# An interleaved attention loop: projections at other steps, and ring rows laid side by side

## The chip, the cores and the metric

The kernel runs on one core of a Trainium2 chip. The metric is the device time of one execution in microseconds (us); less is better. All times here come from the kernel before the change: from its timed runs, and from one profiled execution.

## What is computed

The reference takes x of four batches x 512 tokens x 256 features and applies four residual blocks: attention with 16 heads of 16 features, a feed-forward block with a Walsh-Hadamard transform, a gated memory block (a scan with decay), and the feed-forward block again. Each starts with a layer norm. Cut to the attention, which is all that the change touches:

```python
Q = (x @ Wq.T + bq).reshape(B, S, H, Hd).transpose(0, 2, 1, 3)
K = (x @ Wk.T + bk).reshape(B, S, H, Hd).transpose(0, 2, 1, 3)
V = (x @ Wv.T + bv).reshape(B, S, H, Hd).transpose(0, 2, 1, 3)
scores = jnp.einsum('bhqd,bhkd->bhqk', Q, K) / jnp.sqrt(jnp.float32(Hd))
attn = jax.nn.softmax(scores, axis=-1)
out = jnp.einsum('bhqk,bhkd->bhqd', attn, V)
return out @ Wo.T + bo
```

## The kernel before

**The loop.** After a short start (about 60 us) all attention runs in one loop of 128 steps, `K`, 32 for each batch `b`; `s` is the step within the batch. Every engine has its own copy of the loop, and they meet only at semaphores. A step works on one pair of heads and 128 keys. TensorE issues, for each half `h`, a pair of score matmuls (a pair runs side by side in two halves of the array): `score_kq(K, h)` gives transposed scores for the exponential, and `score_qk(K + 13, h)` gives scores of 13 steps later, of which only the row maximum is wanted. ScalarE takes two exponentials a step (line 631), VectorE two row maxima (line 752). In each odd step TensorE also multiplies probabilities with values (`weigh_values`, four matmuls seen as eight weight loads in the trace), between the pairs of the two halves.

**One bank for everything else.** PSUM has eight banks: three for each kind of score, one (`OB`) for the output of `weigh_values`, and one, `MB`, that all the rest shares, at the end of a step, behind both pairs. In batch `b` that is, in this order: two layer-norm transposes for the next batch (steps 0 and 2), the maxima's transpose (steps 5, 13, 21, 29, line 408), the Q and K projections of the next batch (`project_qk`, n = 0 to 3, each in two halves in neighbouring steps), the output projection of the batch before (`out_projection`, two halves, each again in two), and the V projection of the next batch (`project_v`, likewise). The lists `QK_AT`, `OUT_AT` and `V_AT` at lines 28 to 30 say at which steps they start. As they share a bank, TensorE waits ahead of each for the evacuation of the one before: `qk_f` (ScalarE's bias add of a Q/K part), `mt_ready` (ScalarE's copy of the transposed maxima), `x_done` (VectorE's `add_attention`), `v_copied`.

**From a projection to the ring.** A Q/K part n of the next batch goes: ScalarE adds the bias (`qk_evacuate`, step QK_AT[n] + 1, line 566), then rounds it to the high part `qh` (`qk_split`, step + 2); GpSimd subtracts to get the low part `ql` (`qk_lo_part`, step + 3, line 960); the SyncE queue, SP, copies them with DMAs to `ring` (`ring_load`, its place in SP's program is step + 2). A ring load is six DMAs of 128 KB: two for each of the three row groups of 16 features (high, high or low, low or high), one per half of the partitions. There are two buffers of `qh` and `ql`, so `qk_split(n)` waits for the ring load of n - 2.

**The maxima's way.** A group of eight steps needs the negated row maxima as two extra rows of `ring`. VectorE's maxima are split by GpSimd (`split_max`, steps 3, 11, 19, 27), transposed on TensorE (steps 5, 13, 21, 29), copied by ScalarE to `mT` (`max_evacuate`, same step), and moved by SP with two small DMAs (`max_rows`, line 195). `wait_kq` makes TensorE wait for these rows (`mrow_in`) at every eighth step, three steps after the transpose.

**The SP queue** runs in program order and waits in line. By step: maxima at 5, ring loads 0 and 1 at 8 and 11, maxima at 13, ring loads 2 and 3 at 16 and 19, maxima at 21 and 29. In batch 0, four DMAs of the memory block's weights (`layout`, line 203) stand at step 20, and in batch 3 two weight loads (line 200) at step 0.

**The output's way.** `OB` is transposed by VectorE (`transpose_out`, line 804) in step 2 of each group of eight, behind both row maxima of the step; `weigh_values` of the next step waits for that. Then a reciprocal (line 808) at step 3, GpSimd's division (`divide`, line 995) in the same step, and every second time `transpose_back` to `AOf` at step 5, whose high part ScalarE makes at steps 6 and 24 and whose low part GpSimd makes at 7 and 25. GpSimd adds the bias to V and places it (`place_values`) at steps 29 to 31 and step 2.

**After the loop** come the rest of the last batch's attention, four feed-forward chunks, four memory chunks and four feed-forward chunks, which the change does not touch.

Of the kernel before, what the change touches and what calls it, by code (L numbers as in the profile page):

```python
# [5 lines left out]
F32 = mybir.dt.float32  # L6
# [7 lines left out]
HEADS, HD = 16, 16  # L14
# [8 lines left out]
LEAD = 13  # L23
# [1 line left out]


LN_AT = (0, 2)
QK_AT = (6, 9, 14, 17)
OUT_AT = (19, 22)
V_AT = (25, 27)  # L30
MAX_AT = 5
NORM_AT = 24
STAT_AT = 12
PLACE_AT = 29

HALF = 64
KROWS, MROW = 3 * HD, 3 * HD
ROW_OF = ((0, 0, 1), (0, 1, 0))
LAG = 2
DMA = 16  # L40
EPS = 1e-5
# [6 lines left out]
def build(nc, x, wq, wk, wv, wo, bqk_d, bv, bo, mv_, mg, mq, bgq_d, mo, w1, w2, w3, ident_d, had_d, out):  # L48
    ctx = ExitStack()
    with ctx:  # L50
# [90 lines left out]

        def rows(qk, n_part, blk):

            return [slice(HALF * blk + i, HALF * blk + KROWS, 3) for i, p in enumerate(ROW_OF[qk]) if p == n_part]

        def by_half(v, raw):

# [8 lines left out]
        def _(sp):  # L156
# [21 lines left out]
            def ring_load(b, n):  # L178

                mt, qk = n // 2, n % 2  # L180
                for part, t, ready in ((0, qh, qk_hi), (1, ql, qk_lo)):
                    sp.wait_ge(ready, 4 * b + n + 1)
                    for blk in range(2):
                        for r in rows(qk, part, blk):
                            sp.dma_start(ring[r, b % 2, qk, 4 * mt:4 * mt + 4, :].bitcast(F32),  # L185
                                         t[HALF * blk:HALF * blk + HALF, n % 2, :].bitcast(F32))\
                                .then_inc(ring_in[n], DMA)

# [58 lines left out]
        def _(pe):  # L247
# [125 lines left out]
            for K in range(STEPS * BATCH):  # L373
                b, s = K // STEPS, K % STEPS
                for h in range(2):
                    wait_kq(K, h)
                    if K + LEAD < STEPS * BATCH:
                        wait_qk(K + LEAD, h)
                    score_kq(K, h)
                    if K + LEAD < STEPS * BATCH:  # L380
                        score_qk(K + LEAD, h)
                    if h == 0 and s % 2 and K >= 3:
                        weigh_values((K - 3) // 2)
                for dt in range(KD):
                    if s == LN_AT[dt]:

                        pe.wait_ge(xns_ready, b + 2)
                        if dt == 0:
                            pe.wait_ge(mt_ready, min(GROUPS * b + 1, LAST_GROUP))
                        else:  # L390
                            pe.wait_ge(x_f, 2 * (b + 1) + 1)
                        ln_transpose(dt, MB)
                if s % 8 == MAX_AT:
                    S = (K + LEAD) // 8 - 1
                    if S < LAST_GROUP:
                        pe.wait_ge(ml_done, S + 1)
                        pe.wait_ge(mt_ready, S)
                        if s // 8 == 0:
                            pe.wait_ge(x_f, 2 * (b + 2))
                        elif s // 8 == 1 and b < BATCH - 1:  # L400
                            pe.wait_ge(qk_f, 4 * (b + 1) + 2)
                        elif s // 8 == 2 and b:
                            pe.wait_ge(x_done, 2 * b - 1)
                        elif s // 8 == 2:
                            pe.wait_ge(qk_f, 4 * (b + 2))
                        elif s // 8 == 3 and b < BATCH - 1:
                            pe.wait_ge(v_copied, 2 * (b + 2))
                        nc.tensor.transpose(MB[0:32, 0:P], ms[:, :, :, :].rearrange("p a b k -> p (a b k)"),
                                            ident[:, :]).then_inc(mps_ready, 1)
                if b < BATCH - 1:  # L410
                    for n in range(4):
                        if s == QK_AT[n]:
                            if n == 0:
                                pe.wait_ge(x_hi, 2 * (b + 2))
                            if n % 2:
                                pe.wait_ge(qk_f, 4 * (b + 1) + n)
                            else:
                                pe.wait_ge(mt_ready, (K + LEAD) // 8)
                            project_qk(b + 1, n, range(3))
                        if s == QK_AT[n] + 1:  # L420
                            project_qk(b + 1, n, range(3, 6))
                    for half in range(2):
                        if s == V_AT[half]:
                            if half:
                                pe.wait_ge(v_copied, 2 * (b + 1) + 1)
                            elif b:
                                pe.wait_ge(x_done, 2 * b)
                            else:
                                pe.wait_ge(mt_ready, (K + LEAD) // 8)
                        if s in (V_AT[half], V_AT[half] + 1):  # L430
                            project_v(b + 1, half, s - V_AT[half])
                if b:
                    for half in range(2):
                        if s == OUT_AT[half]:
                            if half == 0:
                                pe.wait_ge(aol_done, 2 * b)
                                if b < BATCH - 1:
                                    pe.wait_ge(qk_f, 4 * (b + 2))
                                else:
                                    pe.wait_ge(mt_ready, (K + LEAD) // 8 - 1)  # L440
                            else:
                                pe.wait_ge(mt_ready, (K + LEAD) // 8)
                        if s in (OUT_AT[half], OUT_AT[half] + 1):
                            out_projection(half, s - OUT_AT[half])
            weigh_values(STEPS * BATCH // 2 - 1)
# [104 lines left out]
        def _(act):  # L550
# [71 lines left out]
            for K in range(STEPS * BATCH):  # L622
# [17 lines left out]
                if s == 6 and b:  # L640
                    act.wait_ge(aof_ready, 2 * b)
                    hi(AOh[:, 3, :], AOf[:, :]).then_inc(aoh_done, 1)
                if s == 24:
                    act.wait_ge(aof_ready, 2 * b + 1)
                    if b:
                        act.wait_ge(wo_ready, 2 * b)
                    hi(AOh[:, 2, :], AOf[:, :]).then_inc(aoh_done, 1)
# [63 lines left out]
        def _(dve):  # L711
# [117 lines left out]
            for K in range(STEPS * BATCH):  # L829
# [13 lines left out]
                if b:  # L843
                    if s == OUT_AT[0] + 1:
                        add_attention(b - 1, 0)
                    if s == OUT_AT[1] + 1:
                        add_attention(b - 1, 1)
                if b == 0 and s in (10, 14):
                    c = 2 + (s == 14)
# [100 lines left out]
        def _(pool):  # L950
# [86 lines left out]
            for K in range(STEPS * BATCH):  # L1037
# [7 lines left out]
                    divide(K // 8 - 1)  # L1045
                if s == 7 and b:
                    output_lo(2 * b)
                if s == 25:
                    output_lo(2 * b + 1)
                if s == 2 and b:  # L1050
                    place_values(b, GROUPS - 1)
                if b < BATCH - 1:
                    for n in range(4):
                        if s == QK_AT[n] + 3:
                            qk_lo_part(b + 1, n)
                    if PLACE_AT <= s < PLACE_AT + 3:
                        place_values(b + 1, s - PLACE_AT)
                if b == 0 and s in (11, 15):
                    c = 2 + (s == 15)
                    reciprocal_deviation(TT * c, TT, c + 1)  # L1060
# [54 lines left out]
```

## Time and profile before

| | us |
|---|---|
| timed runs, median (lowest to highest) of 3 | 645.49 (641.78 to 649.57) |
| the profiled execution's own time | 645.49 |
| its span, first to last instruction | 643.4 |
| outside the span | 2.1 |

The engines are PE (TensorE matmuls), PEld (TensorE weight loads, beside PE), DVE (VectorE), ACT (ScalarE), POOL (GpSimd) and SPq (SyncE's DMA queue). `L249` is line 249, the helper that records every matmul, so a matmul is told by its tiles: `PS<-ring` are scores, `PS<-PR,Vp` is `weigh_values`, `PS<-xTh,WAl` and the like a Q/K projection, `PS<-WAh,xTl` a V projection, `PS<-WOh,AOl` an output projection. Batches 0 to 3 start at about 51, 120.6, 181.8 and 243 us; batch 2 is read closely below, and its steps lie as those of batch 1.

### The profile page before, as it was taken

What the parts mean: (1) busy time and instruction counts of PE and PEld (TensorE: products, weight loads), DVE (VectorE), ACT (ScalarE), POOL (GpSimd) and SP (SyncE); (2) the same over time, 40 slices, a digit from 0 to 9 for tenths busy, and PEclk for the clock granted to TensorE, in tenths of its full rate; (3) what the DMA queues carried; (4) which work ended last, traced back from release to release, by engine and by line L of the source; (5) the groups of instructions that cost most, each with busy time, mean ns of one, the idle gap of its engine ahead of it and who ended that gap; (6) DMA issues with size and microseconds to landing.
All of it is one profiled execution on the core that took longest, in us unless ns stands there. A gap on an engine that the chain in (4) does not pass through costs nothing.

```text
span 643.4 us, 8775 instructions
## 1 busy us (share of the span) xinstructions
PE 583.5 (91%) x3240; PEld 399.5 (62%) x3240; DVE 386.4 (60%) x740; ACT 303.0 (47%) x543; POOL 157.6 (24%) x174
## 2 busy tenths in 40 slices
PE   2887986899989998788999999999999899999997
PEld 2533333334433442233788888888877788888886
DVE  5695884777878788841544445454888544445333
ACT  2315773777677667446333333334445342433331
POOL 1492221432153235602110010101333210100100
PEclk9956996999999999778999999999999999999999
DMA  6633232013102303000100000000000001010100
GB/s 211 163 115 132 83 109 75 2 51 108 43 2 85 114 3 133 0 2 2 66 1 1 0 2 1 2 0 1 2 1 1 1 0 34 1 34 0 34 1 33
DMA packets 17777, 26.51 MB, mean 41 GB/s; under 512 B 2440, under 2 KB 10632, under 8 KB 17352
## 3 DMA queue, kind: packets, MB, share of 16 engines
q1 hardware_dynamic: 16760, 25.18, 12.9%
q10 hardware_dynamic: 976, 0.79, 0.4%
q8 instruction: 26, 0.43, 0.3%
q14 instruction: 15, 0.12, 0.1%
HBM read 10.88 MB, written 5.24 MB: 25 GB/s over the span
## 4 chain that ended last, share of the span: by engine, by line
PE 65%; DVE 11%; issue 8%; POOL 4%; SPq 4%; ACT 4%; DMA 3%; DVEq 0%; POOLq 0%; ACTq 0%
PE PS L249 63%; DVE mxr L752 6%; SPq L185 3%; PE PS L260 2%; DMA ring<-mT 2%; POOL xTl L960 2%; DVE XNs L732 1%; DVE OT L804 1%; ACT xTh L552 1%; DMA X<-in_x 1%; POOL X L1006 1%; DVE PR L929 1%; POOL Vp L985 1%; ACT PR L631 1%; ACT PR L678 1%
## 5 line engine op out<-in xcount | busy, mean ns | idle before, releaser
L752 DVE TENSOR_REDUCE mxr<-PS 128x1 f32<-128x512 f32 x256 | 164.0, 681 | 56.0 <-PE PS L249 55.8
L249 PE MATMUL PS<-xTh,ring 128*128 128x512 f32 x608 | 193.0, 393 | 2.6 <-POOL xTl L960 2.6
L631 ACT ACTIVATE PR<-PS 128x512 f32<-128x512 f32 x256 | 142.4, 598 | 85.0 <-PE PS L249 84.1
L249 PE MATMUL PS<-ring 50*128 50x512 f32 (+1 forms) x512 | 123.4, 496 | 25.8 <-DMA ring<-mT 9.9
L249 PEld LDWEIGHTS PS<-xTh,ring 128*128 128x128 f32 x608 | 114.1, 189 | 27.0 <-POOL xTl L960 2.8
L249 PEld LDWEIGHTS PS<-ring 50*128 50x128 f32 (+1 forms) x512 | 52.0, 198 | 121.1 <-ACT PR L631 70.6
L249 PE MATMUL PS<-xTl,ring 128*128 128x512 f32 x304 | 114.3, 392 | 0.0
L884 DVE TENSOR_TENSOR PR<-PR,PS 128x512 f32<-128x512 f32 x64 | 43.8, 684 | 92.5 <-PE PS L249 89.7
L552 ACT ACTIVATE AOh<-PR 128x512 fp32r<-128x512 f32 x72 | 45.5, 632 | 108.2 <-DVE PR L884 96.2
L249 PE MATMUL PS<-PR,Vp 128*32 128x512 f32 x512 | 74.2, 653 | 12.3 <-DVE OT L804 11.6
L960 POOL TENSOR_TENSOR xTl<-xf,xTh 128x512 fp32r<-128x512 f32 x30 | 43.2, 1453 | 157.3 <-ACT xTh L552 157.3
L743 DVE TENSOR_TENSOR AOl<-PR,AOh 128x512 fp32r<-128x512 f32 x72 | 51.1, 709 | 50.3 <-ACT AOh L552 50.3
L663 ACT ACTIVATE PR<-PS 128x512 f32<-128x512 f32 x64 | 38.2, 596 | 77.5 <-PE PS L249 77.5
L249 PE MATMUL PS<-W2h,AOh 128*128 128x256 f32 x256 | 72.4, 283 | 0.0
L249 PE MATMUL PS<-W2l,AOh 128*128 128x256 f32 x256 | 72.4, 283 | 0.0
L249 PE MATMUL PS<-W2h,AOl 128*128 128x256 f32 x256 | 72.2, 282 | 0.0
L249 PEld LDWEIGHTS PS<-xTl,ring 128*128 128x128 f32 x304 | 57.2, 189 | 9.9
L249 PEld LDWEIGHTS PS<-W2h,AOl 128*128 128x128 f32 x256 | 48.9, 191 | 1.9
L249 PEld LDWEIGHTS PS<-W2l,AOh 128*128 128x128 f32 x256 | 48.9, 191 | 1.9
L249 PEld LDWEIGHTS PS<-W2h,AOh 128*128 128x128 f32 x256 | 49.0, 191 | 0.0
L953 POOL TENSOR_TENSOR veps<-mom,eps 128x4 f32<-128x4 f32 x16 | 3.5, 218 | 120.1 <-DVE mom L722 120.1
L260 PE MATMUL PS<-ident,XNs 128*128 128x128 f32 x128 | 19.7, 296 | 12.2 <-DVE XNs L732 12.2
(93 smaller groups left out, 577.1 us busy)
## 6 DMA issues: line engine op xcount, KB each, us to landing
ring<-qh SPq DMA_DIRECT2D x64, 128.0 KB, 3.2
ring<-ql SPq DMA_DIRECT2D x32, 128.0 KB, 3.2
ring<-weight_scratch SPq DMA_DIRECT2D x3, 1024.0 KB, 4.9
X<-in_x SPq DMA_DIRECT2D x4, 512.0 KB, 4.7
weight_scratch<-in_w SPq DMA_DIRECT2D x2, 1024.0 KB, 6.6
out<-X SPq DMA_DIRECT2D x4, 512.0 KB, 2.9
PR<-in_w SPq DMA_DIRECT2D x1, 1024.0 KB, 8.4
ring<-mT SPq DMA_DIRECT2D x32, 8.0 KB
```

The costliest lines, as they stand in the source:

```text
L185: sp.dma_start(ring[r, b % 2, qk, 4 * mt:4 * mt + 4, :].bitcast(F32), t[HALF * blk:HALF * blk + HALF, n % 2, :].bitcast(F32))\
L249: return nc.tensor.matmul(dst, lhsT, rhs, start=start, stop=stop, skip_group_check=True)
L260: last = nc.tensor.transpose(bank[:, t * P:(t + 1) * P], XNs[:, t, dt * P:(dt + 1) * P], ident[:, :])
L552: return nc.scalar.activation(dst, src, ACT.Copy, scale=scale)
L631: nc.scalar.activation(PR[:, j % 8, :], PS[:, KQ0 + j % 3, :], ACT.Exp, scale=HD ** -0.5)\
L663: nc.scalar.activation(PR[:, f % 2, :], PS[:, f % 2, :], ACT.Silu).then_inc(sg_done, 1)
L678: nc.scalar.activation(dst, bank, ACT.Sigmoid, bias=bias).then_inc(done, 1)
L732: return nc.vector.tensor_scalar(XNs[:, t, :], X[:, x_tile, :], mom[:, column:column + 1, 0], rstd[:, column:column + 1], ALU.subtract, AL ...
L743: return nc.vector.tensor_tensor(dst, src, h.bitcast(F32), ALU.subtract)
L752: nc.vector.tensor_reduce(mxr[:, S % 2, blk, TT * p + t:TT * p + t + 1], PS[:, QK0 + i % 3, :], AX.X, ALU.max, negate=True).then_inc(max_d ...
L884: nc.vector.tensor_tensor(PR[:, 2 + f % 2, :], PR[:, f % 2, :], PS[:, 2 + f % 2, :], ALU.mult)\
L960: return nc.gpsimd.tensor_tensor(dst, src, h.bitcast(F32), ALU.subtract)
```

## The change

The places of the Q, K, V and output projections move to earlier steps, with some of the work that hangs on them. The waits for `MB` follow the new order. The 16 rows of a row group in `ring` lie in neighbouring partitions, where they were interleaved with a stride of three partitions. The matmuls contract over the same rows.

```diff
-QK_AT = (6, 9, 14, 17)
-OUT_AT = (19, 22)
-V_AT = (25, 27)
+QK_AT = (5, 8, 10, 14)
+OUT_AT = (16, 18)
+V_AT = (22, 25)
...
-PLACE_AT = 29
+PLACE_AT = 25
...
-ROW_OF = ((0, 0, 1), (0, 1, 0))
+ROW_OF = ((0, 1, 0), (1, 0, 1))
...
-            return [slice(HALF * blk + i, HALF * blk + KROWS, 3) for i, p in enumerate(ROW_OF[qk]) if p == n_part]
+            return [HALF * blk + HD * i for i, p in enumerate(ROW_OF[0] if qk == KI else (0, 0, 1)) if p == n_part]
...
-                            sp.dma_start(ring[r, b % 2, qk, 4 * mt:4 * mt + 4, :].bitcast(F32),
+                            sp.dma_start(ring[r:r + HD, b % 2, qk, 4 * mt:4 * mt + 4, :].bitcast(F32),
...
                         pe.wait_ge(ml_done, S + 1)
-                        pe.wait_ge(mt_ready, S)
                         if s // 8 == 0:
                             pe.wait_ge(x_f, 2 * (b + 2))
                         elif s // 8 == 1 and b < BATCH - 1:
-                            pe.wait_ge(qk_f, 4 * (b + 1) + 2)
+                            pe.wait_ge(qk_f, 4 * (b + 1) + 3)
                         elif s // 8 == 2 and b:
-                            pe.wait_ge(x_done, 2 * b - 1)
-                        elif s // 8 == 2:
-                            pe.wait_ge(qk_f, 4 * (b + 2))
+                            pe.wait_ge(x_done, 2 * b)
...
                             if n == 0:
                                 pe.wait_ge(x_hi, 2 * (b + 2))
-                            if n % 2:
+                                pe.wait_ge(mt_ready, (K + LEAD) // 8)
+                            elif n == 3:
+                                pe.wait_ge(mt_ready, (K + LEAD - 1) // 8)
+                            else:
                                 pe.wait_ge(qk_f, 4 * (b + 1) + n)
-                            else:
-                                pe.wait_ge(mt_ready, (K + LEAD) // 8)
...
-                            if half:
+                            if half == 0:
+                                pe.wait_ge(mt_ready, (K + LEAD - 1) // 8)
+                            else:
                                 pe.wait_ge(v_copied, 2 * (b + 1) + 1)
-                            elif b:
-                                pe.wait_ge(x_done, 2 * b)
-                            else:
-                                pe.wait_ge(mt_ready, (K + LEAD) // 8)
...
                             else:
-                                pe.wait_ge(mt_ready, (K + LEAD) // 8)
+                                pe.wait_ge(x_done, 2 * b - 1)
...
-                if s == 24:
+                if s == 22:
                     act.wait_ge(aof_ready, 2 * b + 1)
...
-                    if s == OUT_AT[1] + 1:
+                    if s == OUT_AT[1] + 2:
                         add_attention(b - 1, 1)
...
-                if s == 25:
+                if s == 23:
                     output_lo(2 * b + 1)
...
-                    if PLACE_AT <= s < PLACE_AT + 3:
-                        place_values(b + 1, s - PLACE_AT)
+                    if PLACE_AT + 2 <= s < PLACE_AT + 5:
+                        place_values(b + 1, s - PLACE_AT - 2)
```

By step, SP's queue then has: maxima at 5, ring loads 0, 1 and 2 at 7, 10 and 12, maxima at 13, ring load 3 at 16, maxima at 21 and 29. GpSimd's low parts stand at steps 8, 11, 13 and 17 (before: 9, 12, 17 and 20), behind the division where they share a step.

## Rows read from the trace of the kernel before

**Rows 1.** The page: busy time of TensorE; the chain that ended last, by line.

```profile
PE 583.5 (91%) x3240; PEld 399.5 (62%) x3240; DVE 386.4 (60%) x740; ACT 303.0 (47%) x543; POOL 157.6 (24%) x174
...
PE PS L249 63%; DVE mxr L752 6%; SPq L185 3%; PE PS L260 2%; DMA ring<-mT 2%; POOL xTl L960 2%; DVE XNs L732 1%; DVE OT L804 1%; ACT xTh L552 1%; DMA X<-in_x 1%; POOL X L1006 1%; DVE PR L929 1%; POOL Vp L985 1%; ACT PR L631 1%; ACT PR L678 1%
```

**Rows 2.** Stretches: length, busy us (instructions) per engine, granted clock, DMA share, GB/s.

```profile
121.00:182.00 61.00, 56.13 (x342) 24.66 (x340) 47.40 (x80) 43.70 (x84) 19.40 (x25) 1.00 0.18 54
...
243.00:306.00 63.00, 51.96 (x269) 19.44 (x273) 34.41 (x59) 37.94 (x74) 22.10 (x24) 0.86 0.09 35
```

**Rows 3.** Waits of TensorE in batch 1: total us, times, longest.

```profile
PE PS L249 <- DVE OT L804: 3.0, 4, 1.2
...
PE PS L249 <- DMA ring<-mT: 1.4, 3, 0.6
```

**Rows 4.** Timeline of PE, batch 2: start, us, what, [idle before <- releaser].

```profile
202.57 1.06 PE L249 MATMUL PS<-PR,Vp 128*32 128x512 f32 x8 [0.57 <-DVE OT L804]
...
204.97 0.50 PE L249 MATMUL PS<-ring 50*128 50x512 f32 x2 [0.43 <-DVE mxr L752]
...
206.83 0.28 PE L408 MATMUL PS<-ident,ms 128*32 128x128 f32 x1
...
207.73 0.72 PE L249 MATMUL PS<-xTh,WAl 128*128 128x512 f32 x2
...
208.62 0.49 PE L249 MATMUL PS<-ring 50*128 50x512 f32 x2
...
211.73 0.97 PE L249 MATMUL PS<-ring 50*128 50x512 f32 x6 [0.31 <-DMA ring<-mT]
```

**Rows 5.** Timeline of ACT, batch 2.

```profile
192.56 0.25 ACT L552 ACTIVATE mT<-PS 32x128 f32<-32x128 f32 x1
...
196.84 0.69 ACT L566 ACTIVATE qf<-PS,bqk 128x512 f32<-128x512 f32 x1 [0.30 <-PE PS L249]
```

**Rows 6.** Timeline of POOL, batch 2.

```profile
205.07 0.62 POOL L995 TENSOR_TENSOR OTn<-OT,rec 128x256 f32<-128x256 f32 x1 [2.70 <-DVE rec L808]
...
205.65 1.28 POOL L960 TENSOR_TENSOR ql<-qf,qh 128x512 fp32r<-128x512 f32 x1
```

**Rows 7.** Timeline of SP's queue, batch 2.

```profile
205.24 2.47 SPq L185 DMA_DIRECT2D ring<-qh  x4
...
207.75 1.25 SPq L185 DMA_DIRECT2D ring<-ql  x2
...
209.04 1.36 SPq L195 DMA_DIRECT2D ring<-mT  x2
```

**Rows 8.** Timelines of PE and of SP's queue, batch 0.

```profile
102.58 1.65 PE L249 MATMUL PS<-ring 50*128 50x512 f32 x6 [6.29 <-DMA ring<-mT]
...
98.62 1.39 SPq L195 DMA_DIRECT2D ring<-mT  x2
```

**Rows 9.** Stretches as in rows 2; the clock is the last but two.

```profile
278.05:281.47 3.42, 1.88 (x12) 0.50 (x10) 2.40 (x5) 1.67 (x4) 1.04 (x3) 1.00 0.00 0
...
281.47:288.29 6.82, 6.82 (x24) 3.54 (x24) 1.31 (x2) 2.28 (x4) 0.00 (x0) 0.50 0.01 2
...
100.56:110.80 10.24, 8.22 (x32) 4.50 (x32) 4.83 (x9) 3.77 (x7) 1.47 (x2) 0.50 0.12 42
...
124.45:127.87 3.42, 2.19 (x16) 0.86 (x16) 2.52 (x5) 2.46 (x5) 1.96 (x2) 1.00 0.01 2
```

**Rows 10.** Timeline of PE, batch 3.

```profile
280.34 1.07 PE L249 MATMUL PS<-PR,Vp 128*32 128x512 f32 x8 [1.54 <-DVE OT L804]
...
286.57 1.89 PE L249 MATMUL PS<-PR,Vp 128*32 128x512 f32 x8
```

**Rows 11.** Lines 185 and 200: ns min/median/max of an issue; landing of line 185.

```profile
L185 SPq DMA_DIRECT2D ring<-qh x64: 545/597/1032, 17.5 to 222.1; - x64
...
DMA to landing us min/median/max: 2.5/3.2/4.1
...
L200 SPq DMA_DIRECT2D ring<-weight_scratch x3: 326/355/430, 242.4 to 305.0; - x3
```

## The prediction

> **What bounds the kernel now.** I read the page first. TensorE is busy for 583.5 of 643.4 us, and the chain that ended last runs 63% on its matmuls; SP's ring loads (line 185, 3%) and the maxima's DMAs (2%) also stand on it [rows 1]. So matmul work is not to be shortened by a reordering, and what counts is each place where TensorE waits, and the clock it runs at. The stretches say where there is room: batch 1 is 61.0 us, with 56.1 of matmul, at full clock; batch 3 has 52.0 in 63 us, at 0.86 [rows 2]. The waits of TensorE in batch 1 come to some 5 us: 3.0 for VectorE's transpose of the output (four times), 1.4 for the maxima's rows (three times) [rows 3]. The timelines give the rest. In batch 0 stands one wait of 6.29 us for the maxima's DMAs, which SP issued at 98.62 behind ring load 3 and four weight DMAs [rows 8]. Last, the clock: it is at half (0.50) from 100.56 to 110.80, behind that wait, and from 281.47 to 288.29, behind a stretch of 3.42 us with 1.88 of matmul; a stretch with 2.19 of 3.42 was followed by no fall [rows 9]. A `weigh_values` takes 1.07 us of TensorE at full clock and 1.89 at half [rows 10].
>
> **Part 1: projections moved.** No matmul is added or removed. Half a Q/K part takes 0.89 us (207.73 to 208.62) [rows 4], and so does half an output or V part, within a few hundredths. Each costs the same at its new place; what changes is which waits it fills. Three sorts of wait change in every batch:
>
> - Step 5: the first Q projection now comes right behind the maxima's transpose, and waits for ScalarE's copy of it. In batch 2 that copy ends at 192.56 + 0.25 = 192.81 [rows 5], and TensorE would be there at about 192.4: +0.4. At least 0, at most 1.0 (the copy behind a late exponential of 0.6).
> - Step 10: the third part waits for the bias add of the second, 0.7 us [rows 5], with two pairs (0.67) in between: about 0.2. It costs nothing, since the next `weigh_values` waited 0.57 for VectorE anyway [rows 4]. If that cover were gone it would cost its 0.2.
> - Step 13: the wait of 0.43 for a row maximum [rows 4] goes, because half a projection (0.89) now stands ahead of it, and the same wait comes up at step 28, where V has left: 0.
>
> Of the four waits of 0.6 to 1.2 for VectorE's transpose [rows 3], those of steps 11, 19 and 27 keep half a part in front of them in batches 1 and 2. In batch 0 step 18 has none left: that wait grows from 0.6 to about 1.7, +1.1.
>
> **Part 2: what SP's queue now has ahead of step 13's maxima.** This is the term that decides. Before, ring load 1 (steps 11, 205.24 to 209.00) was ahead of the maxima's DMAs at 209.04, and TensorE already waited 0.31 for them at step 16, at 211.73 [rows 4, 7]. Now ring load 2 is ahead too, another six DMAs at 0.64 each. Followed through batch 2:
>
> - `weigh_values` of step 11 starts at 202.57 [rows 4]. It moves by 0.4 (step 5) and by the 0.89 of work now ahead of it: 203.9.
> - GpSimd's low part of Q/K part 1 stands behind the division, which hangs on that step: it ended at 205.65 + 1.28 = 206.93 [rows 6], so 4.36 behind `weigh_values`. Now 208.2. SP waits for it, then issues its two DMAs (1.3): 209.5.
> - Ring load 2, whose parts are ready by then: 6 x 0.64 = 3.8, to 213.4. Then the maxima's two DMAs; the second started 0.70 behind the first, and TensorE went on 2.0 behind that (209.74 to 211.73) [rows 4, 7]: 216.1.
> - TensorE took 211.73 - 0.31 - 202.57 = 8.85 from that `weigh_values` to step 16. Now without the 0.43, with one more half part (0.89) and a short wait of 0.3 for the copy at step 14: from 203.9 to 213.5.
>
> So it stands still for 2.6 us at step 16, where it waited 0.31. Against before, step 16 is 216.1 - 211.7 = 4.4 later, of which 1.8 is Q/K part 3, done earlier: +2.6, and with step 28's 0.4 a batch is 3.0 longer. Bounds: 1.0, if low part 1 didn't hold SP (then 1.7 less), and 4.5, if TensorE finds the maxima's landing late by another 1.5. Batches 1 and 2 together +6.0. Batch 0, where the same wait was longer before, +2.3.
>
> **Part 3: what SP no longer has ahead of step 21's maxima.** Ring load 3 stands at step 16, not 19. In batch 0 the four weight DMAs are then issued before ScalarE has copied the maxima, and the wait of 6.29 [rows 8] goes: TensorE needs some 4 us from that transpose to step 24, the copy and the two DMAs 3.5. I take -6.3 (at least 5, if the weight DMAs still fill the engines when the maxima's come). With it goes the half clock of 100.56 to 110.80, in which 8.2 us of matmul ran [rows 9]: at full clock 4.1 less at most, 2.7 taken, as part of it was the pace of VectorE. Batch 0 in sum: 2.3 - 6.3 - 2.7 + 1.1 + 0.4 = -5.2.
>
> **Part 4: batch 3.** It has no ring loads, only the output projection, four times 0.89, now at steps 16 to 19. Half a part comes in front of the wait of 1.54 at step 19 [rows 10] and fills 0.9 of it. The stretch before 281.47 is then not the idle one that it was, and the fall to half clock, in which 6.82 us of matmul ran [rows 9], doesn't come: -3.4. What is late next are the maxima's rows at step 24, with nothing left to fill the way there: +1.1. Sum -3.2, between -5 and 0.
>
> **Part 5: clock.** The new waits of 2.6 are of the kind behind which the clock fell. I expect the fall in three batches, each 6.8 us at half, 3.4 lost at most, 2.7 in batches 1 and 2, 1.8 in batch 0 (whose VectorE sets the pace there). With a chance of 0.8 each: +6.0.
>
> **Part 6: rows side by side.** The number and size of the DMAs stay. An issue takes 0.60 us, and a landing 3.2 [rows 11], and SP's 0.64 spacing, not the engines, sets the pace. I take 0. Bounds: the issue falls to 0.36, that of line 200, whose target is whole neighbouring partitions [rows 11]; or each DMA keeps the queue for twice the spacing. On this the Trainium skill has a rule, in SBUF — State Buffer, section "Door 1: The DMA port swizzle": a DMA's rate goes by how many of 16 ports its partitions reach, and 16 neighbouring partitions reach 4, where a stride of three reaches 8. By its port rate (an estimate from that page) 128 KB would take 1.2 us instead of 0.6, about twice the spacing. This trace shows landings of 2.5 to 4.1 with a median of 3.2, so at 8 ports no backlog.
>
> **Sum.** -5.2 + 6.0 - 3.2 + 6.0 = +3.6 on the profiled execution's 645.5, which is also the median of the timed runs: 649. A measurement of this kernel can tell about 1%, 6.5 us, from no change.
>
> **The rivals.**
>
> - *The waits come, the clock holds.* All as above without part 5: 645.5 - 2.4 = 643. For it: batches 1 and 2 never fell, with waits up to 1.2. Against: a wait of 1.54 and its neighbours were enough in batch 3. Chance 0.25.
> - *The ring loads queue up (slower).* The DMA engines take longer for a DMA with neighbouring target rows than SP takes to issue the next. At twice the spacing, the maxima's DMAs of step 13 land behind 18 DMAs x 1.28 = 23 us from ring load 0's start at about 198.5, plus latency: 224, and the stall at step 16 is 10.7 instead of 2.6. It decides from where a DMA occupies the engines for more than 0.64 us. Three batches x 8.1 on top of 649: 673. For it: three loads nearly back to back leave no time to recover. Against: no landing in the trace grows along a load. Chance 0.13.
> - *Issues get cheaper (faster).* At 0.36 an issue, 18 DMAs end 4.5 us sooner. The low part of part 1 still gates, but the new waits of 2.6 (and the clock falls behind them) go: batch 0 -5.2 - 2.3 - 0.6, batches 1 and 2 +0.1 each, batch 3 -3.2: 634. Against: the maxima's DMAs of 8 KB take as long to issue as those of 128 KB (1.36 for two) [rows 7]. Chance 0.12.
> - The forecast itself: 0.50, with its own range 645 to 654.
>
> Faster by over 1% is the third rival and a little of the first: 0.13. Slower by over 1% is the second and a third of the forecast: 0.30. Within 1%: 0.57. The range leaves out the second rival and a part of the third: 637 to 658.
>
> **What would show it.** In batches 1 and 2, TensorE idle 2 to 3 us at step 16 until `DMA ring<-mT`, SP's queue full from step 7 to there, and a half clock behind it. In batch 0 no wait over 1 us at step 24. In batch 3 the output projections at full clock. Landings of line 185 still about 3.2. Wrong are parts 2 and 5 if step 16 waits under 1 us; part 6 if the issues or landings of line 185 move; part 3 if batch 0 keeps a wait of several us.

## The result and the profile after

| | before | after |
|---|---|---|
| median (lowest to highest), us | 647.1 (641.78 to 649.57) | 671.54 (669.97 to 678.2) |
| span of the profiled execution, us | 643.4 | 674.4 |

The change makes the kernel slower: the ratio of the times is 1.0409, with a 95% interval of 1.031 to 1.0509, over four runs of each. The forecast was 649, with a range of 637 to 658; the case that came is the second rival, priced at 673. Ratios, here and below, are of means and leave out executions that ran longer at a lower granted clock than the others of their kernel; the medians have them all.

The page of the kernel after. Read it against [rows 1]: the busy time of TensorE, with the same 3240 matmuls, is up by 15 us (583.5 to 598.4), so part of the loss is clock and the rest is idle time. In the chain that ended last, `DMA ring<-mT` (the maxima's way into the ring) and `DMA ring<-ql` are up. The landings of the ring loads, 3.2 in [rows 11], are now 4.9 and 5.4.

```profile
PE 598.4 (89%) x3240; PEld 406.4 (60%) x3240; DVE 389.3 (58%) x740; ACT 303.2 (45%) x543; POOL 157.3 (23%) x174
...
q1 hardware_dynamic: 16760, 25.18, 20.5%
...
PE PS L249 68%; DVE mxr L748 6%; SPq L185 3%; DMA ring<-mT 3%; PE PS L260 2%; DVE XNs L728 1%; DMA ring<-ql 1%; DVE OT L800 1%; DMA X<-in_x 1%; DVE PR L925 1%; SPq L195 1%; ACT xTh L548 1%; ACT PR L674 1%; DVE ring L823 1%; ACT xf L548 1%
...
ring<-qh SPq DMA_DIRECT2D x64, 128.0 KB, 4.9
ring<-ql SPq DMA_DIRECT2D x32, 128.0 KB, 5.4
```

The line of DMA queue q1 matters most. The page of before has the same packets and MB for it:

```profile
q1 hardware_dynamic: 16760, 25.18, 12.9%
```

There they keep the 16 DMA engines for 12.9% of 643.4 us, which is 83 us, and here for 20.5% of 674.4, which is 138. Of the DMAs themselves the change touches only the target partitions of the 96 ring DMAs, and e1 and e2 below bear this out; 55 us over 96 DMAs is 0.58 us more for each.

Waits of TensorE over the whole span (total us, times, longest):

```profile
PE PS L249 <- DMA ring<-mT: 21.2, 7, 6.3
...
PE PS L249 <- DVE OT L800: 10.1, 12, 1.8
PE PS L249 <- DVE mxr L748: 9.5, 12, 3.4
PE PS L249 <- DVE qf L783: 5.7, 1, 5.7
```

Before, the first of these came to 9.9 us. Now it has three waits of over 6 us, one in each of batches 0 to 2, and the last line is one wait of 5.7 in the start, behind the first ring loads (1.6 before).

Stretches of the kernel after, from each batch's first exponential to the next (columns as in [rows 2]):

```profile
57.70:136.10 78.40, 67.35 (x312) 27.28 (x308) 47.80 (x93) 43.35 (x83) 19.17 (x26) 0.74 0.41 81
136.10:207.70 71.60, 60.84 (x342) 27.26 (x340) 47.67 (x80) 43.73 (x85) 19.37 (x25) 0.90 0.35 46
207.70:279.30 71.60, 60.84 (x342) 27.31 (x340) 49.03 (x89) 43.64 (x84) 20.55 (x27) 0.90 0.36 46
279.30:337.50 58.20, 48.97 (x265) 18.04 (x261) 34.31 (x58) 37.46 (x73) 22.13 (x24) 0.88 0.10 37
```

Batch 1 takes 71.6 us where it took 61.0 in [rows 2]. Its matmuls take 60.84 instead of 56.13 (4.7 more, at a granted clock of 0.90 instead of 1.00), and what is left, TensorE idle, is 10.8 instead of 4.9 (5.9 more). That sum is 10.6.

Batch 2 in the kernel after, timelines of PE, of POOL and of SP's queue. They answer to [rows 4], [rows 6] and [rows 7]:

```profile
229.31 1.07 PE L249 MATMUL PS<-PR,Vp 128*32 128x512 f32 x8 [0.39 <-DVE OT L800]
...
238.14 0.62 PE L249 MATMUL PS<-xTl,WAh 128*128 128x512 f32 x2
244.91 1.22 PE L249 MATMUL PS<-ring 50*128 50x512 f32 x4 [6.14 <-DMA ring<-mT]
...
248.36 1.93 PE L249 MATMUL PS<-PR,Vp 128*32 128x512 f32 x8
```

```profile
232.39 1.28 POOL L956 TENSOR_TENSOR ql<-qf,qh 128x512 fp32r<-128x512 f32 x1
```

```profile
223.81 2.51 SPq L185 DMA_DIRECT2D ring<-qh  x4
226.36 1.24 SPq L185 DMA_DIRECT2D ring<-ql  x2
229.00 2.83 SPq L185 DMA_DIRECT2D ring<-qh  x4
233.70 1.19 SPq L185 DMA_DIRECT2D ring<-ql  x2
234.94 2.61 SPq L185 DMA_DIRECT2D ring<-qh  x4
237.59 1.23 SPq L185 DMA_DIRECT2D ring<-ql  x2
238.87 1.34 SPq L195 DMA_DIRECT2D ring<-mT  x2
```

Up to SP's last line this is the schedule that the prediction worked out. The low part ends at 232.39 + 1.28 = 233.67, 4.36 behind the `weigh_values` of step 11 (forecast 4.36); the maxima's DMAs are issued 9.56 behind it (forecast 213.4 - 203.9 = 9.5). What follows is not. TensorE goes on 6.0 us behind the start of that pair, where it took 2.7 in [rows 4, 7] (209.04 to 211.73). So it stands for 6.14, not 2.6, and the difference of about 3.4 was spent while the maxima's rows were on their way, behind the ring loads in the DMA engines.

How the landings grow along one load shows in two windows of line 185 in the kernel after, the first DMA of ring load 0 in batch 2, and the fifth and sixth (issue to landing):

```profile
DMA to landing us min/median/max: 3.4/3.4/3.4
...
DMA to landing us min/median/max: 5.0/5.2/5.4
```

The six land after 3.37, 3.81, 4.21, 4.62, 5.01 and 5.40 us: 0.41 more each, though SP issues one in 0.64. So each keeps the engines for 0.64 + 0.41 = 1.05 us. Before, the six of that load landed after 3.01, 3.06, 3.36, 3.27, 3.12 and 3.05: no growth. With 1.05 a DMA and the 3.4 - 1.05 = 2.35 that are latency, 18 of them from 223.81 are in by 223.8 + 18.9 + 2.35 = 245.1, and TensorE went on at 244.91. In the DMA view of this stretch (225 to 240 us; packets, MB, share of 16 engines) the queue is full throughout:

```profile
q1 hardware_dynamic: 1190, 1.97, 103.7%
```

Last, what the clock did behind the wait (stretches, columns as in [rows 9]):

```profile
237.89:241.30 3.41, 0.88 (x3) 0.40 (x3) 1.02 (x2) 1.28 (x2) 0.00 (x0) 1.00 1.10 130
241.30:254.95 13.65, 10.04 (x38) 5.75 (x38) 5.21 (x13) 3.88 (x7) 2.65 (x4) 0.50 0.58 76
```

For 13.65 us TensorE has 1.2 GHz instead of 2.4; a `weigh_values` takes 1.93 there. The forecast had 6.8.

### The profile page after: what moved, and what is told of

Read it like the earlier page. It is cut to its first block, busy times and chain, and to the rows that moved or that the text cites. A ratio compares the mean times of both kernels' runs of the same rounds, so it can differ in the third digit from the quotient of the medians.

```text
span 674.4 us, 8773 instructions
## 1 busy us (share of the span) xinstructions
PE 598.4 (89%) x3240; PEld 406.4 (60%) x3240; DVE 389.3 (58%) x740; ACT 303.2 (45%) x543; POOL 157.3 (23%) x174
## 3 DMA queue, kind: packets, MB, share of 16 engines
q1 hardware_dynamic: 16760, 25.18, 20.5%
## 4 chain that ended last, share of the span: by engine, by line
PE 71%; DVE 12%; DMA 5%; SPq 4%; issue 3%; ACT 3%; POOL 2%; DVEq 0%; ACTq 0%; POOLq 0%
PE PS L249 68%; DVE mxr L748 6%; SPq L185 3%; DMA ring<-mT 3%; PE PS L260 2%; DVE XNs L728 1%; DMA ring<-ql 1%; DVE OT L800 1%; DMA X<-in_x 1%; DVE PR L925 1%; SPq L195 1%; ACT xTh L548 1%; ACT PR L674 1%; DVE ring L823 1%; ACT xf L548 1%
## 5 line engine op out<-in xcount | busy, mean ns | idle before, releaser
L249 PE MATMUL PS<-ring 48*128 48x512 f32 (+1 forms) x512 | 130.1, 529 | 41.2 <-DMA ring<-mT 21.2
L249 PEld LDWEIGHTS PS<-ring 50*128 50x128 f32 (+1 forms) x512 | 56.0, 213 | 142.3 <-ACT PR L627 67.0
L880 DVE TENSOR_TENSOR PR<-PR,PS 128x512 f32<-128x512 f32 x64 | 43.8, 684 | 92.0 <-PE PS L249 89.2
L249 PE MATMUL PS<-PR,Vp 128*32 128x512 f32 x512 | 77.9, 683 | 10.8 <-DVE OT L800 10.1
```

Of the source, the lines that this page charges most:

```text
L249: return nc.tensor.matmul(dst, lhsT, rhs, start=start, stop=stop, skip_group_check=True)
L880: nc.vector.tensor_tensor(PR[:, 2 + f % 2, :], PR[:, f % 2, :], PS[:, 2 + f % 2, :], ALU.mult)\
```

## The experiments

**The theory** was made from the traces: with neighbouring rows the ring DMAs take 1.05 us each and queue up, and the maxima's DMAs pay for it only because ring load 2 now stands ahead of them in SP's queue. **The rivals**: the new places of the projections alone do it, by the order in the queue and the clock, and the rows are a bystander; or the rows alone do it, whatever the order. The medians are of 4 to 12 timed runs of each, and a ratio is against 13 to 19 runs of the kernel before on the same chip (e1 to e4 on one, e5 to e8 on another, e9 on a third), whose medians were 646.6, 649.9 and 650.9.

The table has, for the profiled execution of each, the us from its start to the first exponential, then the length of batches 0, 1 and 2, and all the rest; then the median of the timed runs, and the ratio to before with its 95% interval. Of e4 only batches 1 and 2 are given, which ran at full clock.

| kernel | start | b 0 | b 1 | b 2 | rest | median | ratio |
|---|---|---|---|---|---|---|---|
| before | 51.8 | 69.4 | 61.2 | 61.2 | 399.9 | 647.1 | 1 |
| after | 57.7 | 78.4 | 71.5 | 71.7 | 395.1 | 671.54 | 1.0409 [1.031, 1.0509] |
| e1 rows alone | 57.8 | 71.1 | 64.7 | 67.3 | 397.2 | 664.72 | 1.0273 [1.0169, 1.0377] |
| e2 places alone | 54.7 | 70.6 | 66.8 | 68.2 | 395.0 | 654.68 | 1.0147 [1.0073, 1.0221] |
| e3 after, load 2 behind | 57.7 | 66.2 | 63.3 | 63.2 | 394.0 | 646.58 | 1.0016 [0.9977, 1.0055] |
| e4 before, stride two | | | 61.2 | 61.2 | | 648.36 | 1.0049 [1.001, 1.0089] |
| e5 places, load 2 behind | 54.6 | 65.8 | 62.1 | 62.1 | 394.2 | 640.06 | 0.9828 [0.9749, 0.9907] |
| e6 before, weights later | 54.6 | 66.0 | 61.2 | 61.2 | 404.4 | 647.22 | 0.997 [0.9941, 0.9999] |
| e7 parts at 6, 9, 11, 14 | 51.9 | 64.8 | 61.6 | 61.6 | 397.1 | 636.19 | 0.9784 [0.9721, 0.9848] |
| e8 e7 and stride two | 54.7 | 63.9 | 61.6 | 61.6 | 393.9 | 637.36 | 0.9807 [0.975, 0.9865] |
| e9 places, low part first | 54.7 | 65.1 | 65.2 | 65.3 | 394.8 | 648.13 | 1.0029 [0.9973, 1.0084] |

**The rows alone, on the kernel before.**

```diff
-            return [slice(HALF * blk + i, HALF * blk + KROWS, 3) for i, p in enumerate(ROW_OF[qk]) if p == n_part]
+            return [slice(HALF * blk + HD * i, HALF * blk + HD * (i + 1)) for i, p in enumerate(ROW_OF[qk]) if p == n_part]
```

> The kernel before, with the rows of a row group in neighbouring partitions, all else as before. Theory 1, each ring-load DMA now keeps the DMA queue for about 1.04 us while SP issues one every 0.64 us: landings of line 185 grow by about 0.4 us from each DMA of a load to the next, as in the changed kernel (3.4 to 5.4 us); the loop's first exponential comes about 6 us later (57.8 instead of 51.8), each of batches 0 to 2 is 2 to 4 us longer, since step 13's maxima land behind one backlog of about 2 us, and the time is 658 to 665. Theory 2, the earlier places of the projections make the loss and the rows matter only by what queues behind them: landings grow, but the time stays within 1% of before, 641 to 652.

Measured: 664.72 against 646.62, 18.1 us more. Landings of line 185, TensorE's waits for the maxima in the whole span, and the one at step 16 of batch 2:

```profile
DMA to landing us min/median/max: 3.3/4.8/9.5
```

```profile
PE PS L249 <- DMA ring<-mT: 18.4, 10, 6.5
...
225.20 1.65 PE L249 MATMUL PS<-ring 50*128 50x512 f32 x6 [2.68 <-DMA ring<-mT]
```

With the projections at their old places, two ring loads ahead of the maxima are enough for the 3.1 us from the second pair of step 15 to step 16 to become 5.4 in batch 1 and 5.5 in batch 2. So the rows cost by themselves, and by the ratios about two thirds of what the whole change costs. The rival that has them as a bystander is out. But part of the theory is hurt too: there is no ring load 2 ahead of step 13's maxima here, and the rows still cost 6.0 in the start and 1.7, 3.5 and 6.1 in the batches.

**The places alone, rows at stride three.**

```diff
-            return [HALF * blk + HD * i for i, p in enumerate(ROW_OF[0] if qk == KI else (0, 0, 1)) if p == n_part]
+            return [slice(HALF * blk + i, HALF * blk + KROWS, 3) for i, p in enumerate(ROW_OF[0] if qk == KI else (0, 0, 1)) if p == n_part]
...
-                            sp.dma_start(ring[r:r + HD, b % 2, qk, 4 * mt:4 * mt + 4, :].bitcast(F32),
+                            sp.dma_start(ring[r, b % 2, qk, 4 * mt:4 * mt + 4, :].bitcast(F32),
```

> The changed kernel, with the row groups interleaved at a stride of three as before. Theory 1 (rows are the main loss): as the prediction's sum without the backlog, 645 to 654; landings of 3.0 to 3.4 us, the first exponential at 51.8, TensorE idle 2 to 3 us at step 16 of batches 1 and 2, no wait over 1 us at step 24 of batch 0. Theory 2 (places are the main loss): 660 to 672, with 4 us and more of idle time at step 16.

Measured: 654.68, 8.1 us more than before, and 8.1 + 18.1 = 26.2 for the two halves of a change that costs 24.4 in one. Landings of line 185 are as before the change:

```profile
DMA to landing us min/median/max: 2.5/3.1/3.6
```

TensorE at step 16 of batch 2, and behind it, and SP's pair for the maxima:

```profile
225.96 1.22 PE L249 MATMUL PS<-ring 50*128 50x512 f32 x4 [2.75 <-DMA ring<-mT]
...
229.41 1.93 PE L249 MATMUL PS<-PR,Vp 128*32 128x512 f32 x8
```

```profile
223.24 1.36 SPq L195 DMA_DIRECT2D ring<-mT  x2
```

The wait is 2.75 (forecast 2.6), TensorE goes on 2.7 behind the start of that pair as it did before, and the clock is at half behind it (a `weigh_values` of 1.93). The half clock lasts 6.8 us in batch 1 and 10.2 in batch 2. This kernel is what the prediction worked out with its part 6 at nothing. The time is just over the 645 to 654 that was expected, and the start is 54.7 where 51.8 was.

**After, with ring load 2 one step later in SP's program**, so behind the maxima of step 13 and not ahead of them.

```diff
-                            if s == QK_AT[n] + 2:
+                            if s == QK_AT[n] + 2 + (n == 2):
```

> The changed kernel with one edit: in SP's program ring load 2 stands behind the maxima's DMAs of step 13, not ahead of them. Theory 1, SP's order and the backlog of 12 to 18 DMAs make the stall of 6 us at step 16: now only loads 0 and 1 are ahead, the stall falls to 1 to 3 us, the half clock behind it is shorter or gone, and the time is 645 to 658; the 6 us of the start stay. Theory 2, the stall comes from the late low part of part 1 on GpSimd and stays over 4 us: 665 to 672.

Measured: 646.58, ratio 1.0016. One position in a queue takes back all that can be told from the kernel before, with the slow DMAs still in it. Landings, and TensorE's waits for the maxima:

```profile
DMA to landing us min/median/max: 3.4/5.0/9.5
```

```profile
PE PS L249 <- DMA ring<-mT: 6.1, 8, 1.4
```

The landings are those of the kernel after, but little waits for them: at step 16 of batches 1 and 2 TensorE stands for 1.36 and 1.26 us, with no fall of the clock behind. The start stays at 57.7, since the first 12 DMAs are all waited for. Batches 1 and 2 are 2.1 and 2.0 us longer than before. This takes from the second rival, the rows whatever the order, all but the start and these 2. Why e1, which also has two ring loads ahead, loses more shows in batch 2: TensorE goes on as long behind the start of the maxima's pair in both (5.0 us here, 219.52 - 214.52; 5.1 in e1, 225.20 - 220.12), but here SP starts that pair 0.9 us ahead of step 15's second score pair and in e1 0.4 behind it, for ring loads 0 and 1 stand one step earlier. From step 15's second score pair to step 16 it takes 4.2 in batch 1 and 4.1 in batch 2, where e1 has 5.4 and 5.5. That the earlier ring loads are the reason was not tried by itself.

**Before, with two of three row groups at a stride of two.** The third group's rows are neighbours here.

```diff
-            return [slice(HALF * blk + i, HALF * blk + KROWS, 3) for i, p in enumerate(ROW_OF[qk]) if p == n_part]
+            return [slice(HALF * blk + (i, i, 2 * HD)[i], HALF * blk + (2 * HD, 2 * HD, 3 * HD)[i], (2, 2, 1)[i]) for i, p in enumerate(ROW_OF[qk]) if p == n_part]
```

> The kernel before, with two of the three row groups interleaved at a stride of two (partitions 0, 2, ... 30 and 1, 3, ... 31 of a half) and the third in 16 neighbouring partitions (32 to 47). Theory 1, a DMA's rate goes by how far its 16 target partitions are spread, and a spread of 31 is enough: only DMAs to the third group keep the queue longer than 0.64 us, the last landing of a Q load rises only in its low parts, landings stay under 4.2 us, and the time is within 1% of before, 641 to 652. Theory 2, it takes the stride of three, or any overlap of target regions slows it: landings grow by 0.3 us and more at every DMA, as with neighbouring rows, and the time is over 655.

Measured: 648.36, ratio 1.0049. Of ring load 0 in batch 2 the first DMA (stride two), then the fifth and sixth (the third group):

```profile
DMA to landing us min/median/max: 2.6/2.6/2.6
...
DMA to landing us min/median/max: 3.4/3.4/3.5
```

So it is the spread of the target partitions that decides, not a plain order of the rows or the form of the slice: 2.6 at a stride of two, 3.0 at three, 3.4 side by side, each for a DMA that finds no backlog. The faster landings gain nothing, since SP's 0.64 was the pace already.

**e2 with ring load 2 behind the maxima**, the edit of e3.

> Rows interleaved at a stride of three, the new places of the projections, and in SP's program ring load 2 behind the maxima's DMAs of step 13. Theory 1 (the wait of 2.7 us at step 16 and the half clock behind it are all that the new places cost): the wait is under 0.6 us, batches 1 and 2 are 60 to 62.5 us from first exponential to first exponential, batch 0 is 62 to 66, and the time is 634 to 643, faster than before. Theory 2 (the new places cost by themselves, at steps 5, 10 and 28): batches 1 and 2 over 63 us, time 645 to 652.

Measured: 640.06, ratio 0.9828: faster than before, and 1.9% faster than e3, which differs by the rows alone: in the profiles 3.1 in the start and 0.4, 1.1 and 1.0 in batches 0 to 2. So the rows are not free in the right order either; they are only much cheaper. TensorE no longer waits for the maxima at step 16 of batches 0 to 2, the longest wait for them in the whole span (in batch 3) is 0.8, and batches 1 and 2 take 62.1, at full clock:

```profile
PE PS L249 <- DMA ring<-mT: 2.5, 4, 0.8
```

**Before, with the four weight DMAs of batch 0 two steps later**, behind the maxima of step 21.

```diff
-                    if b == 0 and s == 20:
+                    if b == 0 and s == 22:
```

> The kernel before, with the four weight DMAs of the memory block behind the maxima's DMAs of step 21, not ahead of them. Theory 1 (the wait of 6.3 us at step 24 of batch 0 and the half clock behind it are SP's order): that wait under 1 us, batch 0 is 61 to 64 us instead of 69.4, time 636 to 642. Theory 2 (another wait takes its place, for ring load 3 still stands ahead): a wait of 2 to 4 us stays, time 641 to 646.

Measured: 647.22, ratio 0.997: the wait is that of theory 2, and the time is over both ranges. TensorE and SP's queue in batch 0:

```profile
101.12 0.98 PE L249 MATMUL PS<-ring 50*128 50x512 f32 x6 [2.36 <-DMA ring<-mT]
102.03 1.41 PE L249 MATMUL PS<-PR,Vp 128*32 128x512 f32 x8
```

```profile
94.29 2.46 SPq L185 DMA_DIRECT2D ring<-qh  x4
96.80 1.58 SPq L185 DMA_DIRECT2D ring<-ql  x2
98.43 1.34 SPq L195 DMA_DIRECT2D ring<-mT  x2
```

The wait at step 24 is down from 6.29 [rows 8] to 2.36 and not gone: ring load 3, which stands at step 19, is still ahead of the maxima. And 2.36 was enough for the clock, at half for 10.2 us from 102.6. Batch 0 is 3.4 shorter, but all behind batch 2 is 4.5 longer in this profile, with half clock for 27.3 us of batch 3 where before has three falls of 6.8; no edit reaches there. So the weight DMAs were some 3.9 us of that wait and ring load 3 the rest. The places of the change put ring load 3 earlier, and there (e2) no wait is left at step 24.

**e2 with QK_AT = (6, 9, 11, 14).** The first three parts are one step later than in the change (the first two where they were before). Ring load 2 then falls to step 13, behind the maxima, by itself.

```diff
-QK_AT = (5, 8, 10, 14)
+QK_AT = (6, 9, 11, 14)
```

> As the run with stride three and the new places, but Q/K parts at steps 6, 9, 11 and 14 instead of 5, 8, 10 and 14. SP's program then has ring load 2 at step 13 behind the maxima by itself, and the first part waits for the copied maxima a step later. Theory 1: no wait of 0.4 at step 5, none over 0.6 at step 16, batches 1 and 2 of 60 to 62 us, time 633 to 642. Theory 2 (three ring loads close together cost by themselves, whatever their order): over 645.

Measured: 636.19, ratio 0.9784 with an interval of 0.9721 to 0.9848. It beats both kernels, before by 13.7 us by the medians (the two profiled executions are 6.4 apart). Batches 1 and 2, and SP's queue at step 13:

```profile
116.70:178.30 61.60, 56.55 (x342) 24.85 (x340) 47.44 (x80) 43.96 (x84) 19.40 (x25) 1.00 0.18 53
178.30:239.90 61.60, 56.54 (x342) 24.82 (x340) 48.86 (x89) 43.96 (x84) 20.59 (x27) 1.00 0.18 54
```

```profile
205.16 1.37 SPq L195 DMA_DIRECT2D ring<-mT  x2
206.58 2.53 SPq L185 DMA_DIRECT2D ring<-qh  x4
```

The maxima go first, the clock stays at 1.00, and the matmuls take within 0.5 what they took in [rows 2]; these batches are no shorter than before (61.6 for 61.2). The gain is elsewhere: batch 0 is 4.5 shorter than before, and all behind batch 2 is 2.8 shorter.

**e7 with the rows of e4.**

> The same parts at 6, 9, 11 and 14, with the row groups at a stride of two, two and one. If the spread of the target partitions matters only where DMAs queue ahead of something that TensorE waits for, this is the same as the stride of three within 0.5%, 633 to 643; if the slower DMAs to the third group still push the maxima, step 16 waits 1 us longer and the time is 640 to 650.

Measured: 637.36, ratio 0.9807: the same as e7. At a stride of three SP's spacing is the pace already, and a landing of 2.6 instead of 3.0 buys nothing.

**e2 with GpSimd's low part of Q/K part 1 ahead of its division.** This tests the step of part 2 by which that low part holds SP up.

```diff
                 if s % 8 == 3 and (K + 5) // 8 < LAST_GROUP:
                     split_max((K + 5) // 8)
+                if s == 11 and b < BATCH - 1:
+                    qk_lo_part(b + 1, 1)
...
-                        if s == QK_AT[n] + 3:
+                        if s == QK_AT[n] + 3 and n != 1:
```

> The run with the new places and the stride of three, with one edit: on GpSimd the low part of Q/K part 1 stands ahead of the division of step 11, not behind it. Theory 1, as part 2 of the prediction has it: SP waited about 2.2 us for that low part, so its queue is free that much sooner, the wait at step 16 of batches 1 and 2 falls from 2.7 to 0.3 to 1.2 us, the clock holds behind it, and the time is 640 to 648. Theory 2, what TensorE waits for at step 16 is the number of DMAs queued (18), not the late low part: the wait stays over 2 us and the time at 651 to 657.

Measured: 648.13, ratio 1.0029, where e2 has 1.0147. The wait falls from 2.71 and 2.75 only to 1.69 and 1.83, between what the two theories had. SP's queue in batch 2:

```profile
208.77 1.25 SPq L185 DMA_DIRECT2D ring<-ql  x2
211.20 2.60 SPq L185 DMA_DIRECT2D ring<-qh  x4
...
215.12 1.36 SPq L195 DMA_DIRECT2D ring<-mT  x2
```

The low part's two DMAs are no longer late, but SP stands again from 210.02 to 211.20, for the high part of part 2, which ScalarE ends at 211.17. A second producer was right behind the first, which part 2 did not have. The half clock behind the wait lasts 3.4 us instead of 6.8 and 10.2. Batches 1 and 2 are 1.7 and 2.9 shorter than in e2, batch 0 5.5.

## Why the prediction was wrong

The step that failed is part 6, "Rows side by side", at the sentence "I take 0". It held two bounds, and what happened is near its upper one.

- **Part 6.** Taken at 0; e1 measures 18.1 us by itself. The number of DMAs and the 0.60 of an issue stayed (0.597 in the trace after), but a DMA kept the engines for 1.05 us, over the 0.64 of the spacing. The argument against was that no landing before grew along a load; that holds only for the rows of before, and says nothing of how near the engines were to their limit. What would have told stood in the trace. In the stretch of before from 199 to 211 us the 12 DMAs of ring loads 0 and 1 kept the engines for 44.7% of 12 us, so 0.45 us each against a spacing of 0.64, and twice that would be 0.9, over the spacing:

```profile
q1 hardware_dynamic: 978, 1.58, 44.7%
```

- **The rule that I set beside it.** The trace shows 1.05 us for a 128 KB DMA into 16 neighbouring partitions and no more than 0.64 with a stride of three. The Trainium skill, in SBUF — State Buffer, section "Door 1: The DMA port swizzle", counts ports: 4 for the first, 8 for the second, and the estimate from it was 1.2. The direction is right and the size is 0.15 off.
- **The second rival, 673.** Its mechanism and its point ("more than 0.64 us") are what the chip did. That its price came within 2 us was luck, as misses cancel. It took 1.28 a DMA and a stall of 10.7 (its own terms, 224 - 213.5, give 10.5); the stall is 6.1. On the other side it had nothing for the start, where the last of 12 DMAs lands after 7.88 us instead of 3.44 and the first exponential comes 3 to 6 us later, nothing for the longer fall of the clock, and it stood on a base of 649 where e2 has 654.7.
- **Part 2, the order of the queue.** Right: 2.75 and 2.7 in e2 for 2.6, the maxima issued 9.5 behind `weigh_values` of step 11, as forecast. That ring load 2 ahead of the maxima makes the wait is shown by e5 and e7, which move it and lose the wait. That low part 1 is what holds SP is half of it: e9 takes it away and 1.83 of 2.75 stay, for the next part's high part. The lower bound of 1.0 could not be reached that way.
- **Part 5, the clock.** The fall came behind each of the new waits, in e2 for 6.8 us in batch 1 and 10.2 in batch 2, for 6.8 forecast. Batches 1 and 2 of e2 are 5.7 and 7.0 longer than before, for 3.0 + 2.7 = 5.7 forecast. The term of this step that was too small is the length of the fall: in the kernel after, behind waits of 6.1, it is 13.65. (Its own sum is slightly off: 0.8 x (2.7 + 2.7 + 1.8) is 5.8, not 6.0.)
- **Part 3, batch 0.** The wait of 6.29 at step 24 is gone in e2 and after, as forecast. But the batch did not get shorter: in e2 it is 1.2 longer where -5.2 + 1.8, so -3.4, was forecast. A wait of 3.53 stands at step 16 instead, 2.9 more than before, for 2.3 forecast, and the half clock behind it lasts 20.5 us there, from 89.2. Of this I had 1.8 us. Where that order is right, in e5 and e7, batch 0 is 3.6 and 4.5 shorter than before.
- **Part 4, batch 3.** From its first exponential to its last the batch is 3.4 shorter in the kernel after and in e2, for -3.2 forecast. The fall at the output projections is gone, as forecast; they run at full clock, as in the first line below, at step 19, whose wait was 1.54 in [rows 10]. But two terms were missing, and cancel in part: the fall behind a wait of 1.76 for VectorE's transpose, at 265.17 in before (1.75 in both changed kernels), lasts 13.65 us in them where it lasted 6.8, and a third fall of before, in the second line, doesn't come:

```profile
319.56 1.07 PE L249 MATMUL PS<-PR,Vp 128*32 128x512 f32 x8 [0.52 <-DVE OT L800]
...
301.95:308.77 6.82, 6.13 (x21) 1.73 (x21) 0.97 (x2) 1.82 (x4) 0.00 (x1) 0.50 0.38 137
```

- **Part 1.** Small terms, and the ones that can be read hold: the wait for `ACT mT` (step 5) is 0.5 in batch 2, for 0.4. Batch 0's wait at step 19, behind step 18, is 1.31 in the kernel after and 1.02 in e2, for 1.7.

The sum was +3.6 with part 6 at nothing, and e2 measures +8.1 by the medians, just over the upper end of the forecast's own range of 645 to 654. So there is a second miss. In the profiled executions e2 is 11.9 over before. The forecast with the fall of the clock certain in its three batches, and not at 0.8, comes to 4.8; the rest is 4.6 in batch 0, 1.3 for the longer fall in batch 2, and 2.9 in the start, which was in no term, less 1.7 behind batch 2 (4.9 shorter, for 3.2).

What stays open: the start of the kernels with spread rows took 51.8 to 54.7 us from one profiled execution to another, with the same code in it, so that some 3 us of any single profile can't be given to an edit. How long the clock stays at half behind a given wait differs too (10.2 behind 2.36 in e6, 6.8 behind 2.71 in e2, nothing behind 2.56 in e1; 6.8 and 13.65 behind the same wait in batch 3), and what decides it was not found.

## What to carry to other kernels

In a queue that issues in order, small DMAs that an engine waits for belong ahead of the bulk loads that nobody needs for a while: one place in that queue was worth 25 us here with slow DMAs (after against e3) and 15 to 20 with fast ones (e2 against e5, by the medians and by the ratios). Before you change where a burst of DMAs lands, read how long each now keeps the DMA engines (share of the stretch, over the number in it) and hold that against the spacing of the issues; landings that don't grow show only that the limit isn't reached yet. A layout of target rows that spreads over the partitions is worth keeping, and the new places of the projections do pay (2%) once ring load 2 no longer passes a group's maxima; what they gain lies in batch 0 and behind batch 2, not in batches 1 and 2.

## What the runs showed of the hardware

- A DMA of 128 KB into 16 partitions keeps the queue for 1.05 us when they are neighbours; at a stride of three it keeps up with an issue in each 0.64 (0.45 of engine time). Alone, it lands after 3.4 us side by side, 3.0 at a stride of three, 2.6 at two. In the mapping of the Trainium skill's page SBUF — State Buffer, section "Door 1: The DMA port swizzle", the fullest port holds 4, 3 and 2 of the 16 rows: one row more, 0.4 us more.
- The share of queue q1 tells the layout in every run, whatever the time: 138, 130 and 135 us of the engines in the kernel after, e1 and e3; 82 to 84 with a stride of three; 89 and 93 in e4 and e8, where a third of the DMAs go to neighbouring rows.
- Waits of 1.69 to 2.75 us at step 16 of batches 1 and 2 were followed by half clock for 3.4 to 10.2 us in e2 and e9; in e1 one of 2.68 was and one of 2.56 was not. Waits of 1.36 and 1.26 there (e3) were followed by none.
- A wait of 1.75 or 1.76 us in batch 3 was followed by half clock for 6.8 us in the kernel before and for 13.65 in the kernel after.
